# Eight stages of a gated 4-layer block, run by halves of the batch with the next stage's head beside the present loop

## The chip, the cores and the metric

One core of one Trainium2 chip. The metric is the device time of one launch in microseconds (us), as the median of 3 runs. The engines are TensorE (PE in the rows: matmuls, with PEld for its weight loads), VectorE (DVE), ScalarE (ACT), GpSimd (POOL) and SyncE (SP), which issues the DMAs. Each engine works through its own instruction list in order, and they wait for each other on semaphores.

## The reference, cut to what matters

Four layers over x of 4 batches x 256 tokens x 256 features, fp32 throughout. Each layer adds a gated mixer and then a gated feed-forward part, both of the layer norm of x:

```python
x = x + tanh(g_xattn[0]) * mamba(ctx, layernorm(x))       # "mamba": 256 channels x 16 states, scan over 256 tokens
x = x + tanh(g_ffn[0])   * swiglu(layernorm(x))           # "dense": 704 hidden features
x = x + tanh(g_xattn[1]) * attention(layernorm(x), ctx)   # "attention1": 16 heads of 128, rmsnorm of q and k
x = x + tanh(g_ffn[1])   * experts(layernorm(x))          # "m1": 16 experts + a shared one, top 4, 128 hidden each
x = x + tanh(g_xattn[2]) * attention(layernorm(x), ctx)   # "attention2": 16 heads of 16, two softmaxes over 240 + 16 keys
x = x + tanh(g_ffn[2])   * experts(layernorm(x))          # "m2": 8 experts, top 2
x = x + tanh(g_xattn[3]) * quantised(layernorm(x), fside, ctx)  # two int8-like linears per batch, scales from maxima
x = x + tanh(g_ffn[3])   * chosen(layernorm(x))           # top 64 tokens of each batch through a 1024-wide MLP

# in quantised, for each batch and each of the two linears:
s = sqrt(max(amax_x, EPS) / max(amax_w, EPS)); xs, ws = x / s, w * s
x_scale = max(abs(xs), axis=-1) / 127; x_q = clip(round(xs / x_scale))   # the same for w
out = x_q @ w_q.T * x_scale * w_scale.T
```

Nothing in any stage mixes batches, so batches 0 and 1 can be anywhere in the chain while 2 and 3 are elsewhere.

## The kernel before

x stays in the scratchpad as `X`, 8 tiles of 128 tokens (two tiles a batch, four a half of the batch). The whole is one launch with all eight stages in a row. Every engine has a hand-written function for every stage (`mamba_pe`, `dense_pe`, `attention1_pe`, `moe_pe`, ... and the same with `_act`, `_dve`, `_pool`, `_sp`), and `tensor_program`, `scalar_program`, `vector_program` and `gpsimd_program` call them one after the other. There is no planner: the order in which the code is written is the order on each engine, and a table of semaphore counts only turns events ("xT_a", "a1_N", ...) into numbers.

Each stage has a head and a loop. The head is: `norm_dve` (L219) writes (x - mean) / deviation to `xn`; the deviation is a `pow` on POOL (L212); `turn_pe` (L232) transposes the eight tiles of `xn` into PSUM; `turned_act` (L243, L245) and `turned_dve` (L251) copy the result to `xT`. Then come a stage's own first steps: the first projections of attention1 (K L854, Q L851, Wv times Wo "joined" L863, normalised on DVE in L1065 and turned in L872), the router of the experts (L1202) with its top-k on DVE (L1267 to L1301), and for attention2 all of its Q, K and V (L1431 to L1474, turned over in L1462) and the layout steps of DVE and ACT. The loops are:
- dense: for each half of the tokens 6 chunks of gate and up (L735), then for each of 8 tiles the down product (L746).
- attention1: heads outside, 4 batches inside, 64 units of scores L883, maxima L1073, exp L1002, transposes of the probabilities L894, attend L904 (into `Z`, copied by DVE in L1089), result L915 and the addition to X in L1099. The first half of a head's projections stands in one unit and the second in the next; their squares are summed by DVE (L1056), POOL takes the root (L1147), DVE normalises the whole head (L1065), and PE turns it in four groups of 4 transposes spread over the next units.
- m1 and m2: experts outside, the two halves of the tokens inside: gate and up L1215 into PSUM banks 0 to 3, silu L1258, product L1319, down L1227, addition L1330. m1 is 34 such steps and m2 is 16; an expert's weights are loaded once.
- attention2: 32 units of scores L1493, transposes L1506, attend L1522 and output L1531 to L1552.
- quantised: all four batches at once in operations of 2048 columns (L1913, L2060 to L2074), then the matmuls L1995 and L2003, twice; DVE finds the largest values and POOL takes roots.
- chosen: logits L2193, eight rounds of MAX8 and MATCH_REPLACE8 (L2282, L2285) for all four batches together, ranks by scans (L2287 to L2297), then gather L2207, W1 L2223, W2 L2233 and scatter L2245; `finish_sp` stores X in two DMAs.

The next stage's head starts when the last addition of the present one is made: a function for one stage names events of the stage before as its start.

## Time and profile before

| what | value |
| --- | --- |
| time, median of 3 runs | 1220.26 us (1217.33 to 1221.8) |
| the profiled execution: its own time | 1222.57 us |
| its span in the trace | 1221.3 us |
| PE busy | 1044.7 us, 86% of the span, 4734 instructions |
| DVE busy | 756.3 us, 62% |
| ACT busy | 477.0 us, 39% |
| POOL busy | 214.4 us, 18% |
| chain that ended last | PE 71%, DVE 9%, issue 5%, POOL 3%, ACT 2% |
| DMA | 30.60 MB, mean 25 GB/s |

The span is the stretch of the trace from the first to the last instruction; 1.3 us of the execution's own time lie outside it. The busy share is an average over eight stages. The chain is followed back from the last instruction to what released each step, so the 71% of PE in it says where the end is set, and the rest of it is spread over the stage heads and the tail. Per instruction, an fp32 matmul stands in the trace as two records (x16 in the trace is x8 in the program).

### The profile page before, as it was taken

The page shows a single profiled execution, that of the slowest core. Times are in us where ns is not written, and L with a number is a line of the kernel's source. Part 1 is how long each engine was busy: PE and PEld are TensorE (multiplying, and loading weights), DVE is VectorE, ACT ScalarE, POOL GpSimd, SP SyncE. Part 2 cuts the span into 40 slices and gives each one's busy share as a digit, 9 for nine tenths or more (in the row PEclk, how much of TensorE's full clock was granted, in tenths as well). Part 3 has the DMA queues.
Part 4 walks back from the last instruction along what each step waited for, and adds up shares of the span by engine and source line. Part 5 has one row for each costly group of instructions (what it writes and reads, how often), then busy time and mean ns, then how long its engine had stood idle before and what let it go on. Part 6 is the DMA issues. An engine that isn't in the chain of part 4 may idle for free.

```text
span 1221.3 us, 13887 instructions
## 1 busy us (share of the span) xinstructions
PE 1044.7 (86%) x4734; PEld 721.3 (59%) x4734; DVE 756.3 (62%) x1778; ACT 477.0 (39%) x1149; POOL 214.4 (18%) x193
## 2 busy tenths in 40 slices
PE   5777778977999999999899999986999979983438
PEld 1222323556989898989765555565666655553316
DVE  5889993125576767676854444476777755457573
ACT  3554441115666666666411111134655531113401
POOL 2455560012121211111100000032011100002100
PEclk9887798988999999999979999986999988995568
DMA  3000002010000000000011111000000021100010
GB/s 125 0 1 1 1 0 78 0 43 13 27 17 24 23 18 26 14 27 1 32 43 39 39 39 39 27 1 1 1 1 1 1 76 50 39 26 1 1 69 35
DMA packets 10287, 30.60 MB, mean 25 GB/s; under 512 B 1756, under 2 KB 2662, under 8 KB 9576
## 3 DMA queue, kind: packets, MB, share of 16 engines
q1 hardware_dynamic: 9208, 27.84, 6.8%
q10 hardware_dynamic: 1008, 1.86, 0.4%
q8 instruction: 38, 0.62, 0.2%
q14 instruction: 33, 0.27, 0.1%
HBM read 28.65 MB, written 1.05 MB: 24 GB/s over the span
## 4 chain that ended last, share of the span: by engine, by line
PE 71%; DVE 9%; issue 5%; POOL 3%; ACT 2%; DMA 0%; DVEq 0%; POOLq 0%; ACTq 0%; SPq 0%
PE psum L1215 14%; PE psum L1227 7%; PE psum L1493 5%; PE psum L851 5%; PE psum L915 4%; PE psum L904 4%; PE psum L883 4%; PE psum L735 4%; PE psum L872 3%; PE psum L854 2%; PE psum L894 2%; PE psum L1522 2%; PE psum L1506 2%; POOL arena L353 2%; PE psum L746 2%
## 5 line engine op out<-in xcount | busy, mean ns | idle before, releaser
L1215 PE MATMUL psum<-xT,arena 128*128 128x512 f32 x400 | 184.3, 605 | 0.0
L1215 PEld LDWEIGHTS psum<-xT,arena 128*128 128x128 f32 x400 | 77.8, 195 | 77.9 <-issue 75.5
L1258 ACT ACTIVATE arena<-psum 128x512 f32<-128x512 f32 x50 | 29.8, 597 | 217.5 <-PE psum L1215 217.5
L1319 DVE TENSOR_TENSOR arena<-psum,arena 128x512 f32<-128x512 f32 x50 | 34.5, 691 | 118.4 <-PE psum L1215 118.3
L1147 POOL TENSOR_TENSOR arena<-arena,mhalf 128x8 f32<-128x8 f32 x32 | 53.3, 1664 | 270.9 <-DVE arena L1059 270.9
L411 PE MATMUL psum<-arena,ident 128*128 128x512 f32 x128 | 77.7, 703 | 22.8 <-POOL arena L353 22.4
L353 POOL TENSOR_TENSOR arena<-arena 128x512 f32<-128x512 f32 x64 | 82.4, 1308 | 78.5 <-DVE arena L656 75.8
L1227 PEld LDWEIGHTS psum<-arena 128*128 128x128 f32 x400 | 76.0, 190 | 30.8 <-issue 23.0
L1227 PE MATMUL psum<-arena 128*128 128x256 f32 x400 | 94.2, 379 | 0.0
L1330 DVE SCALAR_TENSOR_TENSOR X<-psum,arena,X 128x256 f32<-128x256 f32 x192 | 83.3, 479 | 7.8 <-PE psum L1227 7.8
L656 DVE TENSOR_TENSOR_SCAN arena<-psum,arena 128x512 f32<-128x512 f32 x64 | 74.5, 1203 | 4.5 <-ACT psum L531 4.2
L1099 DVE SCALAR_TENSOR_TENSOR X<-psum,arena,X 128x256 f32<-128x256 f32 x128 | 55.8, 478 | 33.9 <-PE psum L915 33.9
L1493 PE MATMUL psum<-arena 64*128 64x256 f32 x256 | 69.0, 413 | 9.0 <-DVE arena L1716 8.1
L915 PE MATMUL psum<-arena 128*128 128x256 f32 x256 | 66.0, 380 | 1.3 <-DVE X L1099 1.3
L883 PE MATMUL psum<-arena 128*128 128x256 f32 x256 | 66.5, 384 | 0.0
L904 PE MATMUL psum<-arena 128*128 128x256 f32 x256 | 65.9, 380 | 0.0
L212 POOL TENSOR_TENSOR rstd<-rstd,mhalf 128x4 f32<-128x4 f32 x16 | 17.3, 1081 | 276.2 <-DVE rstd L205 276.1
L1493 PEld LDWEIGHTS psum<-arena 64*128 64x128 f32 x256 | 48.5, 199 | 27.9 <-issue 19.9
L851 PE MATMUL psum<-arena,xT 128*128 128x128 f32 x512 | 62.6, 275 | 1.5 <-ACT arena L977 1.3
L1002 ACT ACTIVATE arena<-psum,arena 128x256 f32<-128x256 f32 x128 | 59.9, 478 | 9.9 <-DVE arena L1076 9.9
L1089 DVE COPY arena<-psum 128x256 f32<-128x256 f32 x64 | 26.8, 419 | 58.2 <-PE psum L904 58.2
L851 PEld LDWEIGHTS psum<-arena,xT 128*128 128x128 f32 x512 | 59.7, 192 | 1.9 <-issue 1.4
(277 smaller groups left out, 1992.3 us busy)
## 6 DMA issues: line engine op xcount, KB each, us to landing
arena<-in_moe SPq DMA_DIRECT2D x25, 384.0 KB, 3.1
arena<-in_w SPq DMA_DIRECT2D x16, 384.0 KB, 3.1
arena<-in_w SPq DMA_DIRECT2D x2, 1024.0 KB, 6.4
arena<-in_gu SPq DMA_DIRECT2D x1, 1280.0 KB, 5.9
...
```

Of the source, the lines that this page charges most:

```text
L353: nc.gpsimd.tensor_tensor(m.HC[:, v, :], m.Hs[:, v, :], m.Cs[:, s % 2, :], ALU.mult).then_inc(*tick("HC", s, c))
L411: nc.tensor.matmul(bank[m.bank_Y[h][c]], k.ident[:, :], m.HC[:, 2 * (s % 2) + c, :], start=False, stop=n == NSTATE - 1).then_inc(*tick("y_ ...
L656: nc.vector.tensor_tensor_scan(m.Hs[:, 2 * (s % 2) + c, :], bank[m.bank_dA[c]], m.dBu[:, c, :], 0.0, ALU.mult, ALU.add).then_inc(*tick("sc ...
L851: mm = nc.tensor.matmul(bank[b][:, j * P:(j + 1) * P], k.xT[:, c, t * P:(t + 1) * P], m.W[:, p, c * P:(c + 1) * P], start=c == 0, stop=c = ...
L883: mm = nc.tensor.matmul(bank[w][:, j * S:(j + 1) * S], m.Q[:, p, b * S + j * P:b * S + (j + 1) * P], m.K[:, p, b * S:(b + 1) * S], start=T ...
L904: mm = nc.tensor.matmul(bank[4][:, 0:S], m.ctok[:, 2 * b + c, :], m.PT[:, w, c, :], start=c == 0, stop=c == 1)
L915: mm = nc.tensor.matmul(bank[5][:, j * D:(j + 1) * D], m.Z[:, w, j * P:(j + 1) * P], m.M[:, h % 2, :], start=True, stop=True)
L1002: e = nc.scalar.activation(m.Pr[:, w, j, :], bank[w][:, j * S:(j + 1) * S], ACT.Exp, bias=m.nb[:, w, j:j + 1], scale=m.SCALE, accum_out=m. ...
L1215: mm = nc.tensor.matmul(bank[b], m.W[:, slot, which, c * P:(c + 1) * P], k.xT[:, c, cols], start=c == 0, stop=c == DC - 1)
L1227: mm = nc.tensor.matmul(bank[b][:, j % 2 * D:(j % 2 + 1) * D], m.H[:, r, j * P:(j + 1) * P], m.W[:, slot, 2, :], start=True, stop=True)
L1330: nc.vector.scalar_tensor_tensor(k.X[:, t, :], bank[b][:, j % 2 * D:(j % 2 + 1) * D], w, k.X[:, t, :], ALU.mult, ALU.add).then_inc(*tick(" ...
L1493: mm = nc.tensor.matmul(bank[2 * u + e][:, j * S:(j + 1) * S], m.Qb[r:r + 64, h % 4, c, j * P:(j + 1) * P], m.Kb[r:r + 64, c, :], start=Tr ...
```

## The change

Every stage's function takes a half `h`, or loops over its halves outside and heads or experts inside. So the second half's head can be done beside the first half's loop, and the next stage's first head beside the second half's loop. The head of a stage is now a Python generator (`head_pe`, `attention1_head_pe`, `moe_head_pe`, `attention2_head_pe`, `quantised_pe`, `chosen_pe` and the same for the other engines); the loop calls `step(beside)` once per unit, which emits the generator's next piece there, and `rest(beside)` emits what is left. A piece writes to PSUM banks that are given by `beside_...`: 6 and 7 beside dense and attention1, 4 and 5 beside attention2, and beside the experts `pair_of(i)`, which are two of the four gate/up banks of that loop. For m2 a unit has four such points instead of one. The two last stages run as `both(quantised half 1, chosen half 0)`, one piece of each in turn, and then chosen half 1 alone.

What goes with it:
- In attention1 the loop is 32 passes of (half, head) with 2 units (batches) each. Pass N + 2 is projected in pass N (K and Q, 4 tiles each), normalised in the odd unit, and turned with all 8 transposes in the first unit of the next pass. The joined product of all 16 heads is kept (`M`, now 16 slots); a head's weights are loaded twice.
- The experts' weights are loaded once per half (34 loads in m1, 16 in m2) into 3 slots instead of 2.
- The scratch region (`ARENA`) grows from 34304 to 42240 fp32 numbers per partition, so dense's weights have a place of their own and are loaded at the start.
- In attention2's head the root is taken by POOL (`pow`) and not by ACT's Sqrt.
- `xT` is copied for both halves by ACT and DVE, one chunk of features each.

The core of the diff:

```diff
+def step(beside):
+    next(beside, None)
+def rest(beside):
+    for _ in beside:
+        pass
...
-def dense_pe(k, m):
+def dense_pe(k, m, h, beside):
...
-    turn_pe(k, "d", 1)
-    n = 0
-    for h in range(2):
...
+            k.free[b] = [(("d_silu", "d_mul")[which], n)]
+        step(beside)
     pe.wait_ge(*at("down_in"))
-    for t in range(NT):
-        b = t % 4
+    for t in range(HT * h, HT * h + HT):
+        b = 4 + t % 2
...
+        step(beside)
+    rest(beside)
...
+def attention1_head_pe(k, m):
+    mamba_left(k, k.pe)
+    a1_joined_pe(k, m, 0)
+    yield
+    yield
+    turn_pe(k, "a1", 0, (6, 7))
+    yield
+    for N in range(2):
+        for q in range(2):
+            a1_project_pe(k, m, N, q)
+        yield
+    a1_joined_pe(k, m, 1)
+    yield
+    a1_turn_pe(k, m, 0)
+    yield
...
+    for u in range(m.UNITS):
+        N, first = u // 2, u % 2 == 0
+        if u + 1 < m.UNITS:
+            scores(u + 1)
+        if first and N + 1 < m.PASSES:
+            a1_turn_pe(k, m, N + 1)
+        transposed(u)
+        if first and N + 2 < m.PASSES:
+            a1_project_pe(k, m, N + 2, 0)
+        elif not first and N + 2 < m.NH:
+            a1_joined_pe(k, m, N + 2)
...
-    def gate_up(st):
-        slot, h = st // 2 % 2, st % 2
+    def gate_up(st):
+        slot, h, w = st % m.SLOTS, st // m.total, st % 2
...
     for st in range(m.steps):
+        if st + 1 == m.total:
+            rest(beside[0])
         if st + 1 < m.steps:
             gate_up(st + 1)
         down(st)
+        step(beside[st // m.total])
...
+def both(*parts):
+    parts = list(parts)
+    while parts:
+        parts = [p for p in parts if next(p, parts) is not parts]
+        yield
...
 def tensor_program(k, st):
     mamba_pe(k, st.mamba)
-    dense_pe(k, st.dense)
-    attention1_pe(k, st.attention1)
-    moe_pe(k, st.moe1)
-    attention2_pe(k, st.attention2)
-    moe_pe(k, st.moe2)
-    quantised_pe(k, st.quantised)
-    chosen_pe(k, st.chosen)
+    dense_pe(k, st.dense, 0, head_pe(k, "d", 1, beside_dense(0)))
+    dense_pe(k, st.dense, 1, attention1_head_pe(k, st.attention1))
+    attention1_pe(k, st.attention1, (head_pe(k, "a1", 1, beside_attention1(0)),
+                                     later(2, moe_head_pe(k, st.moe1, 0, beside_attention1))))
+    moe_pe(k, st.moe1, (moe_head_pe(k, st.moe1, 1, beside_first_experts),
+                        attention2_head_pe(k, st.attention2, 0, beside_second_experts)))
+    attention2_pe(k, st.attention2, (attention2_head_pe(k, st.attention2, 1, beside_attention2),
+                                     later(4, moe_head_pe(k, st.moe2, 0, beside_attention2))))
+    moe_pe(k, st.moe2, (moe_head_pe(k, st.moe2, 1, beside_points),
+                        quantised_pe(k, st.quantised, 0, beside_points)), 4)
+    rest(both(quantised_pe(k, st.quantised, 1, beside_chosen), chosen_pe(k, st.chosen, 0, beside_quantised)))
+    rest(chosen_pe(k, st.chosen, 1, beside_quantised))
```

TensorE's list in the middle of attention1, before: a bit more than one unit, with its share of the transposes that turn the next head (L872) in groups of four.

```order
L851 MATMUL psum<-arena,xT 128x128 x8
L904 MATMUL psum<-arena 128x256 x2
L915 MATMUL psum<-arena 128x256 x2
L883 MATMUL psum<-arena 128x256 x2
L872 MATMUL psum<-ident,arena 128x128 x4
L894 MATMUL psum<-ident,arena 128x128 x4
L872 MATMUL psum<-ident,arena 128x128 x4
L904 MATMUL psum<-arena 128x256 x2
```

The same place after, one pass of two units: turn L929, transposes of the probabilities L1073, K L908, attend L1082, Q L905, result L1093, scores L1062, joined L918.

```order
L929 MATMUL psum<-ident,arena 128x128 x8
L1073 MATMUL psum<-ident,arena 128x128 x4
L908 MATMUL psum<-arena,cT 128x128 x4
L1082 MATMUL psum<-arena 128x256 x2
L905 MATMUL psum<-arena,xT 128x128 x8
L1093 MATMUL psum<-arena 128x256 x2
L1062 MATMUL psum<-arena 128x256 x2
L1073 MATMUL psum<-ident,arena 128x128 x4
L918 MATMUL psum<-arena 128x256
L1082 MATMUL psum<-arena 128x256 x2
L1093 MATMUL psum<-arena 128x256 x2
L1062 MATMUL psum<-arena 128x256 x2
```

From one turn to the next there is now one projection (K and Q) in the pass and between the last Q and the next turn stand 11 matmuls and 4 transposes; the two projections before were a unit apart and their turns came in four groups over the two units behind them.

VectorE's list at the same place, after: the sums of the squares (L970, L972), the maxima of the scores, the copy of Z (L1185), the normalisation (L978) and the additions (L1194).

```order
L1194 SCALAR_TENSOR_TENSOR X<-psum,arena,X 128x256 x2
L970 TENSOR_REDUCE arena<-arena 128x8
L972 TENSOR_SCALAR arena<-arena 128x8
L1170 TENSOR_REDUCE arena<-psum 128x2
L1173 TENSOR_SCALAR arena<-arena 128x2
L1179 RECIPROCAL arena<-arena 128x2
L1185 COPY arena<-psum 128x256
L978 TENSOR_TENSOR arena<-arena 128x1024
L1194 SCALAR_TENSOR_TENSOR X<-psum,arena,X 128x256 x2
```

Before, the same nine rows occurred, and then for the second half of the head the sums again; a head's normalisation covered 2 x 512 columns twice.

TensorE's list in the second half of m2, after: between the experts' matmuls (L1395, L1409) stand the turns of x and the pieces of quantised half 0 (transposes L2187, first product L2196, second L2244).

```order
L1395 MATMUL psum<-xT,arena 128x512 x4
L1409 MATMUL psum<-arena 128x256 x2
L2187 MATMUL psum<-ident,arena 128x128 x8
L1409 MATMUL psum<-arena 128x256 x2
L1395 MATMUL psum<-xT,arena 128x512 x4
L1409 MATMUL psum<-arena 128x256 x4
L2196 MATMUL psum<-arena 128x128 x8
L1395 MATMUL psum<-xT,arena 128x512 x4
L2196 MATMUL psum<-arena 128x128 x8
```

Before, the same products stood alone behind the last expert.

```order
L1215 MATMUL psum<-xT,arena 128x512 x4
L1227 MATMUL psum<-arena 128x256 x8
L232 MATMUL psum<-ident,xn 128x128 x16
L1966 MATMUL psum<-ident,arena 128x128 x24
L1995 MATMUL psum<-arena 128x128 x32
L2003 MATMUL psum<-arena 128x256 x16
```

Each piece of quantised now waits in TensorE's list for DVE, ACT and POOL, and the experts' matmuls written behind it wait with it.

## Rows read from the trace of the kernel before

**Rows 1.** Windows by stage and head: us, PE PEld DVE ACT POOL, PEclk, DMA share, GB/s
```profile
183.20:190.60 7.40, 1.93 (x10) 1.62 (x10) 5.27 (x15) 0.00 (x0) 2.71 (x4) 0.71 0.59 216
190.60:257.60 67.00, 66.95 (x193) 34.27 (x192) 15.05 (x32) 8.82 (x13) 6.04 (x8) 0.98 0.03 12
257.60:286.70 29.10, 15.62 (x83) 13.68 (x84) 10.44 (x24) 9.81 (x17) 6.15 (x4) 0.74 0.18 59
286.70:605.20 318.50, 315.06 (x2015) 281.91 (x2014) 209.67 (x483) 204.02 (x517) 50.08 (x31) 1.00 0.06 17
605.20:619.50 14.30, 10.76 (x50) 9.70 (x49) 6.00 (x18) 1.86 (x4) 2.96 (x4) 0.53 0.37 131
619.50:796.90 177.40, 177.40 (x545) 103.96 (x545) 89.17 (x208) 22.06 (x37) 0.00 (x0) 0.99 0.11 34
796.90:846.70 49.80, 34.54 (x150) 28.25 (x150) 34.56 (x90) 18.88 (x43) 20.00 (x22) 0.78 0.00 0
846.70:999.10 152.40, 142.88 (x832) 98.12 (x832) 105.36 (x386) 83.03 (x319) 19.24 (x25) 0.96 0.00 1
999.10:1010.20 11.10, 7.68 (x50) 6.92 (x49) 5.31 (x17) 1.86 (x4) 1.29 (x2) 0.79 0.80 305
1010.20:1095.70 85.50, 85.50 (x257) 49.60 (x257) 45.30 (x118) 11.27 (x20) 0.00 (x0) 0.97 0.09 29
1095.70:1169.90 74.20, 26.01 (x137) 20.94 (x136) 52.24 (x118) 24.66 (x37) 12.96 (x10) 0.56 0.00 1
1169.90:1221.30 51.40, 33.47 (x154) 26.25 (x154) 24.38 (x69) 6.03 (x12) 1.72 (x3) 0.80 0.16 62
```

**Rows 2.** The chain that ended last, in attention1: start us, us, what
```profile
295.83 1.79 PE psum L851 x16
...
577.20 1.79 PE psum L851 x16
```

**Rows 3.** Timeline of one head in attention1: start, us, engine line op xcount [idle before]
```profile
309.38 0.60 PE L894 MATMUL psum<-ident,arena 128*128 128x128 f32 x4
309.81 1.95 PE L851 MATMUL psum<-arena,xT 128*128 128x128 f32 x16
311.60 1.03 PE L904 MATMUL psum<-arena 128*128 128x256 f32 x4
313.36 1.03 PE L915 MATMUL psum<-arena 128*128 128x256 f32 x4
315.22 1.21 DVE L1056 TENSOR_REDUCE arena<-arena 128x8 f32<-128x1024 f32 x1
...
320.64 1.21 DVE L1056 TENSOR_REDUCE arena<-arena 128x8 f32<-128x1024 f32 x1
322.13 1.64 POOL L1147 TENSOR_TENSOR arena<-arena,mhalf 128x8 f32<-128x8 f32 x1 [3.78 <-DVE arena L1059]
323.80 1.23 DVE L1065 TENSOR_TENSOR arena<-arena 128x1024 f32<-128x1024 f32 x1 [0.56 <-POOL arena L1147]
325.08 0.66 PE L872 MATMUL psum<-ident,arena 128*128 128x128 f32 x4
```

**Rows 4.** Timeline around the start and end of an experts loop (619 and 1086 us)
```profile
619.95 1.28 ACT L187 ACT_TABLE_LOAD   x1
621.24 0.20 ACT L187 ACTIVATE idle<-idle 128x1 f32<-128x1 f32 x1
...
1087.17 0.69 DVE L1319 TENSOR_TENSOR arena<-psum,arena 128x512 f32<-128x512 f32 x1 [2.56 <-PE psum L1215]
1088.04 1.74 DVE L1330 SCALAR_TENSOR_TENSOR X<-psum,arena,X 128x256 f32<-128x256 f32 x4 [0.17 <-PE psum L1227]
```

**Rows 5.** Timeline of quantised at 1115 us: POOL beside VectorE
```profile
1115.02 4.50 POOL L1913 TENSOR_TENSOR arena<-arena 128x2048 f32<-128x2048 f32 x1 [5.42 <-ACT arena L2022]
1116.81 2.74 DVE L2062 TENSOR_SCALAR arena<-arena 128x8 f32<-128x8 f32 x1
```

**Rows 6.** Timeline of chosen: first and last of the eight rounds
```profile
1179.60 0.42 DVE L2282 MAX8 arena<-arena 4x8 f32<-4x256 f32 x1
...
1186.77 0.34 DVE L2287 TENSOR_SCALAR arena<-arena 4x256 f32<-4x256 f32 x1
```

More of the change, by code:

```diff
@@ L839, in attention1_pe @@
[L839 to L867 removed]
+        self.rs, self.ri = k.place(4, 2), k.place(4, 2)
@@ L949, in attention1_pe @@
         if u >= 1:
             attend(u - 1)
-        if follow and b == 0:
-            project(h, 0, 1)
-        elif follow and b == 3:
-            turn(h, 1, 1)
+        if first and N + 2 < m.PASSES:
+            a1_project_pe(k, m, N + 2, 1)
         if u >= 2:
             result(u - 2)
-    attend(NU - 1)
-    result(NU - 2)
-    result(NU - 1)
-def attention1_act(k, m):
+        step(beside[u // 32])
+    attend(m.UNITS - 1)
+    result(m.UNITS - 2)
+    result(m.UNITS - 1)
+    rest(beside[1])
@@ L1218, in gate_up @@
             k.free[b] = [(("e_silu", "e_mul")[which], tag, st)]
+            if st and points > 1:
+                step(beside[(st - 1) // m.total])
     def down(st):
-        r, slot, h = st % 4, st // 2 % 2, st % 2
+        r, slot, w = st % 4, st % m.SLOTS, st % 2
         pe.wait_ge(*at("e_mul", tag, st))
-        for j in range(4):
-            b = 4 + 2 * h + j // 2
+        for j in range(HT):
+            b = 4 + 2 * w + j // 2
             if j % 2 == 0:
@@ L1306, in moe_dve @@
-def moe_dve(k, m, nxt, aside):
+        nc.scalar.activation(m.G[:, r, :], bank[2 * w], ACT.Silu).then_inc(*tick("e_silu", tag, st))
+    table_act(k, ACT.Silu, tag)
+    silu(0)
+    for st in range(m.steps):
+        if st + 1 == m.total:
+            rest(beside[0])
+        if st + 1 < m.steps:
+            if points > 1:
+                step(beside[st // m.total])
+            silu(st + 1)
+            if points > 1:
+                step(beside[st // m.total])
+        if points > 1:
+            step(beside[st // m.total])
+        step(beside[st // m.total])
@@ L1467, in attention2_pe @@
-    for b in range(B):
-        qb = 4 + b % 4
-        xT_wait(k, pe, "a2", b // 2)
+        nc.tensor.matmul(bank[vb][:, D:], second[0], m.W[:, 4, :], start=True, stop=True).then_inc(*tick("a2_v", b))
+        k.free[vb] = [("a2_V", b)]
+        yield
+    v2 = pair(5)[0]
+    k.bank_ready(v2)
+    for i, b in enumerate(two):
+        mm = nc.tensor.matmul(bank[v2][:, i * D:(i + 1) * D], k.sets[:, 1, b, :], m.W[:, 5, :], start=True, stop=True)
+    mm.then_inc(*tick("a2_v2", h))
+    k.free[v2] = [("a2_V2", h)]
@@ L1573, in attention2_pe @@
             attend(s)
+        step(beside[s // 16])
     turned(B - 1)
@@ new lines, in chosen_pe @@
+    mm.then_inc(*tick("c_RT_ps", h))
+    k.free[b0] = [("c_RT", h, 1)]
+    yield
+    yield
+    one, two = pair(1)
+    k.bank_ready(one)
+    pe.wait_ge(*at("c_sel", h))
+    for c in range(DC):
+        for j in range(HT):
+            mm = nc.tensor.matmul(bank[one][:, c * P:(c + 1) * P], k.xn[:, HT * h + j, c * P:(c + 1) * P],
+                                  v["sel"][:, j, :], start=j == 0, stop=j == HT - 1)
+    mm.then_inc(*tick("c_xg_ps", h))
+    k.free[one] = [("c_xg", h)]
+    k.bank_ready(two)
@@ new lines, in chosen_pe @@
+    for j in range(HT):
+        mm = nc.tensor.transpose(bank[two][:, j * P:(j + 1) * P], v["sel"][:, j, :], k.ident[:, :])
+    mm.then_inc(*tick("c_selT_ps", h))
+    k.free[two] = [("c_selT", h)]
+    yield
+    pe.wait_ge(*at("c_xg", h))
+    pe.wait_ge(*at("c_w1"))
+    for i in range(2):
+        b0 = pair(0)[i]
+        k.bank_ready(b0)
+        for f in range(4 * i, 4 * i + 4):
+            for c in range(DC):
+                mm = nc.tensor.matmul(bank[b0][:, f % 4 * P:(f % 4 + 1) * P], m.W1[:, c, f, :], v["xg"][:, c, :],
+                                      start=c == 0, stop=c == DC - 1)
+        mm.then_inc(*tick("c_h_ps", h, i))
+        k.free[b0] = [("c_gelu", h, 4 * i + 3)]
```

2075 lines of the change are left out of this document (1137 added, 938 removed), and 2 rows, old and new, of the table SHARED.

## The prediction

> **What bounds the kernel now.** I read the busy shares first, then the windows cut at the stages, then the chain that ended last, and last the timeline of one head. The windows [rows 1] show two kinds of stretch. In the loops TensorE is all but full at full clock: dense 66.95 of 67.0 us, attention1 315.06 of 318.5, m1 177.40 of 177.4, m2 85.50 of 85.5, attention2 142.88 of 152.4. In the heads and the tail it is not, and its granted clock is low: 7.4, 29.1, 14.3, 49.8 and 11.1 us of heads at clocks of 0.71, 0.74, 0.53, 0.78 and 0.79, and 74.2 and 51.4 us of quantised and chosen at 0.56 and 0.80. The heads are 111.7 us, the tail 125.6 us; the change can win only there, and pays in the loops. A clock of 0.5 is TensorE's lower level of 1.2 GHz, 1.0 its level of 2.4 GHz.
>
> **The change part by part.** Work on TensorE in a head is its busy time times its clock, since beside a loop it runs at full clock. All numbers are against the span of 1221.3 us.
>
> 1. *Dense's head.* Window of 7.4 us gone. A copy of the turned x (about 0.7) goes to VectorE, which bounds the scan loop, and eight transposes (0.9) stand beside dense: -7.4 + 0.7 + 0.9 = **-5.8**.
>
> 2. *Attention1's head.* 29.1 us gone; its 15.62 x 0.74 = 11.6 us of TensorE work is halved for the first half of the batch but K, Q and the joined product of two passes stay: I take 8.9 us of it beside dense. Before each half's down products PE waits for the last silu, product and their latencies, 0.95 twice, and the first transposes wait for the first half's statistics and exponentials, 2.4: -29.1 + 8.9 + 1.9 + 2.4 = **-15.9**.
>
> 3. *Attention1's loop.* The chain gives 14 heads in 281.4 us, 20.1 a head [rows 2], so 10.05 for half a head, what one pass is now. TensorE's work in a pass is 9.85: matmuls of 128 columns 107 ns a record, of 256 columns 215 ns [rows 3], and the order counts turn 0.87, transposes 0.43, K 0.89, attend 0.87, Q 1.79 (together 4.85), and between Q and the next turn 5.0. But the turn of pass N + 2 waits for the normalisation of what was projected a pass ago. From result to the start of the sums 1.86 (313.36 to 315.22), from sums to the turn 4.44 (320.64 to 325.08: sums 1.21, POOL 1.64, normalise 1.23 and the steps between) [rows 3]: 6.30, against 5.0 of PE work. Pass = 4.85 + 6.30 = 11.15, 1.1 more than before. Before, two projections were apart and the root was taken once a head, far ahead of its turn. 30 passes: +33, and 2 for the pieces of the next heads: **+35**. Bounds: nothing lost if VectorE and POOL come sooner than in these rows (work 9.85 < 10.05, so -6), and +50 if the addition of the unit delays the sums each time by 0.5.
>
> 4. *m1's head.* 14.3 us gone and 1.9 of a cold start behind it: **-16.2**. Its second half beside m1 has 10.76 x 0.53 / 2 = 2.9 of work, and two waits for banks: **+5**.
>
> 5. *Attention2's head.* 49.8 us become 10.2 (last additions and statistics 3.1, fetch by VectorE 3.4, maxima 1.7, exponentials 2.0, by the timeline's steps): **-39.6**. Half of 34.54 x 0.78 = 26.9, less the first scores, 12.0, goes beside m1's second half. The pieces write into the very gate/up banks that the next expert needs, so each turn or projection holds the next gate/up until ACT or VectorE has read it: 0.85 after a turn, up to 2 after the biased ones, together 5.3: **+17.3**. The other half beside attention2, with m2's first head of 2.2: 14.2 and waits of 7, since ACT and VectorE have only 69 and 47 us free of 152.4 [rows 1]: **+21**. Bounds for all waits: 0 if the step's slack (below) takes them, twice if ACT and VectorE serve the loop first.
>
> 6. *m2's head.* 11.1 gone and 2.8 of cold work in and behind it: **-13.9**; its second half beside: **+6**.
>
> 7. *m2's second half with quantised half 0.* An experts step of PE is 85.5 / 16 = 5.34, of VectorE 45.30 / 16 = 2.83 [rows 1]. Eight steps: PE 42.8 + 26.01 x 0.56 / 2 = 7.3, so 50.1; VectorE 22.6 + 26.1 = 48.7. Neither hides the other when each piece waits for an engine and the expert's matmuls stand behind it: + 8. 58 against 42.8: **+16** rounded up.
>
> 8. *The tail.* 125.6 before. Quantised for half a batch pair is 40.5 (its passes of 2048 columns halve, small steps don't), chosen 38 of 51.4, because the rounds of MAX8, 0.42 + 0.08 + 0.40 each and eight of them, have four rows of 256 or two and take 7 us [rows 6] either way. In lockstep: VectorE's own work sum is about 42, one after the other is 78.5; walking the pieces, each step at the longer of its two, gives 61. Then chosen half 1, 38, and 4.5 at the start: 103.5: **-22**. Bounds 42 + 38 + 4.5 and 78.5 + 38 + 4.5.
>
> Sum: -5.8 - 15.9 + 35 - 16.2 + 5 - 39.6 + 17.3 + 21 - 13.9 + 6 + 16 - 22 = -13.1. Span 1208, own time 1209.5 with the 1.3 outside. The profiled execution took 1222.57, 2.3 above the median of 1220.26; taken off, and rounded: **1208 us**.
>
> Edits at nothing: weights loaded twice. The DMAs have 34 GB/s of traffic in m1 and a third slot, with 177 us for 34 loads; attention1's loads have a pass of 10 us each. The larger scratch region costs no time.
>
> **Two rules weighed.** *Table loads.* A load took 1.28 us and the next ACTIVATE began 0.01 later [rows 4]. In m2's first half an Exp now stands between silus: two loads, 2.56. Between gate/up and down, silu 0.60 and product 0.69 have 3.5 of cover, slack 2.2, so 0.4 is exposed, part of the waits above. The Trainium skill, "ScalarE: Activation LUTs", "What ACT_TABLE_LOAD costs", adds a drain of 1380 ns to each 1283 ns load: by it the pair is 5.3 and 3.1 exposed, the sum 3 us higher. This trace shows no such drain. *POOL beside VectorE.* A VectorE operation of 8 columns took 2.74 us beside a POOL operation of 4.50 [rows 5]. Quantised half 0 has half of 12.96 us of POOL, now beside the experts' VectorE work [rows 1]. If that work is blocked by it, term 7 gains up to 6.5. The Trainium skill, "GPSIMD Engine Reference", "Key points", limits the contention to VectorE instructions in a 2-port mode or with two SBUF inputs; the additions read PSUM and one SBUF tensor [rows 4], and by that the gain is 0. I take 0, and the 6.5 goes into the range.
>
> **The rivals.**
> - *A. Attention1's chain is not late.* ACT and VectorE have a tenth less to do per unit of the pass, the sums start right after Q and the wait at the turn is under 0.1. Then term 3 is -6 to -9, the time 1164. For it: PE waited only 3.4 us in the whole loop before. Against: 6.30 against 5.0 by rows with the same order on VectorE.
> - *B. The pieces cost double (slower).* In m1, attention2 and m2 each piece waits for engines that serve the loop, and the waits (2.1 + 5.3 + 7 + 3 + 8 = 25) double, and the lockstep tail runs near the sum of the parts (75 for 61): with half of that margin 14 and 18 of the waits, +32: 1240. Place: the second halves of m1 and m2 and the tail. It decides from 15 us more than in the sum. For: a bank of the loop is lent out. Against: VectorE is at half load in m1 (89.17 of 177.4).
> - *C. The clock falls in attention1.* PE now rests about 1.3 us in every pass. In the heads a PE at 54 to 69% of the time got 0.74 to 0.78, attention2's 94% got 0.96 [rows 1]; if 88% gets 0.9, a pass loses a tenth of its 4.85 on the chain, 15 us, and at 0.82 30: 1238.
> - *D. The pieces' waits are hidden.* All 23 us of terms 4 to 7: 1185.
>
> **How the numbers follow.** Forecast 0.47, own range 1192 to 1224; A 0.15; D 0.10; B 0.16; C 0.12. Same is within 0.5% (1214 to 1226), about what a measurement of this kernel can tell. Faster: 0.30 of the forecast, A and D, 0.55. Same: 0.11 + 0.03 + 0.02 = 0.16. Slower: 0.06 + 0.13 + 0.10 = 0.29. The range 1165 to 1242 leaves half of A and some of B and C outside, under 0.2.
>
> **What would show it.** The windows of after, cut at the stages: attention1's loop at 350 to 357 us; the turn (L929) with an idle time of about 1.3 us released by the normalisation (L978); no window of over 5 us at a low clock ahead of dense, m1 and m2; a gap of about 10 us at attention2's start; m2's second half about 58 us; from its end 103. Wrong would be: a turn that doesn't wait (A), a clock under 0.95 in attention1 (C), a gate/up (L1395) waiting over 2 us on a piece again and again (B), attention2's head still 30 us or more.

## The result, and the profile after

| | before | changed |
| --- | --- | --- |
| median | 1218.8 us (1216.45 to 1221.8, 4 runs on the same chip) | 1237.64 us (1236.35 to 1243.13, 4 runs) |
| ratio | | 1.0162, 95% interval 1.0121 to 1.0203 |
| span of the profiled execution | 1221.3 us | 1235.0 us |

The change makes the kernel 1.6% slower. Faster was forecast, at 1208 us; the measured time lies in the stated range (1165 to 1242), but on the other side of the kernel before. Differences between stages are read below from one profiled execution of each kernel.

The page of the changed kernel, its busy shares and the clock over the span:

```profile
PE 1043.3 (84%) x4768; PEld 711.2 (58%) x4768; DVE 765.8 (62%) x1858; ACT 476.1 (39%) x1146; POOL 258.4 (21%) x206
...
PEclk9878899999999999999999999997989899998566
```

PE's busy time is all but the same as before (1044.7). What is new is POOL: 258.4 us against 214.4, the eight roots of attention2's head (43.4 us), and the chain of the page gives it 9% where it had 3%. The weights that are loaded twice raise the DMA traffic from 30.60 to 46.73 MB; PE waits for none of it.

The windows of the changed kernel, cut at the first matmul of each loop (columns as in [rows 1]): dense, attention1, m1, the gap ahead of attention2, attention2, m2's first half, m2's second half, quantised half 1 with chosen half 0, chosen half 1.

```profile
179.70:255.60 75.90, 74.67 (x270) 42.51 (x268) 26.61 (x57) 17.40 (x28) 11.30 (x11) 1.00 0.09 28
255.60:623.60 368.00, 326.51 (x2053) 286.63 (x2053) 217.48 (x523) 207.59 (x521) 51.89 (x34) 1.00 0.12 37
623.60:828.00 204.40, 196.11 (x637) 117.73 (x636) 105.33 (x242) 28.80 (x48) 36.28 (x23) 0.98 0.20 60
828.00:832.00 4.00, 0.00 (x0) 0.03 (x1) 3.86 (x16) 0.00 (x0) 0.78 (x1) 0.77 0.11 17
832.00:1021.50 189.50, 173.00 (x936) 121.36 (x937) 123.00 (x448) 93.94 (x342) 47.71 (x36) 0.91 0.02 7
1021.50:1076.00 54.50, 53.62 (x172) 30.65 (x171) 28.69 (x85) 9.35 (x14) 1.31 (x2) 0.97 0.32 106
1076.00:1127.30 51.30, 43.71 (x180) 27.07 (x178) 39.56 (x93) 15.18 (x26) 6.36 (x8) 0.97 0.13 39
1127.30:1192.00 64.70, 31.92 (x162) 24.32 (x162) 45.72 (x130) 16.53 (x31) 8.39 (x8) 0.66 0.11 41
1192.00:1235.00 43.00, 20.46 (x94) 15.80 (x94) 21.47 (x64) 3.24 (x10) 1.27 (x2) 0.64 0.03 13
```

From the first matmul of each stage's loop to that of the next, in all kernels of this study (a head stands in the stage ahead of it where it isn't done beside a loop; m2 ends with its last down product). "Start" is everything ahead of dense's first matmul; none of the variants touches the scan there, and it came between 178.3 and 184.0 us.

| us | start | dense | attention1 | m1 | attention2 | m2 | tail | span |
| --- | --- | --- | --- | --- | --- | --- | --- | --- |
| before | 190.6 | 96.1 | 332.8 | 216.9 | 173.8 | 85.6 | 125.5 | 1221.3 |
| changed | 179.7 | 75.9 | 368.0 | 208.4 | 189.5 | 105.8 | 107.7 | 1235.0 |
| e1_turn_later | 181.5 | 75.9 | 338.6 | 208.4 | 189.1 | 105.8 | 108.3 | 1207.5 |
| e2_over_later | 181.0 | 75.9 | 368.0 | 204.6 | 185.4 | 106.4 | 108.6 | 1229.9 |
| e3_tail_serial | 184.0 | 75.9 | 368.1 | 206.6 | 192.3 | 105.9 | 120.2 | 1253.0 |
| e4_piece_first | 183.0 | 75.9 | 368.0 | 200.9 | 192.4 | 105.3 | 107.5 | 1233.0 |
| e5_no_root | 181.9 | 75.9 | 348.8 | 208.4 | 192.3 | 105.9 | 108.0 | 1221.2 |
| e6_q0_alone | 178.3 | 75.9 | 367.9 | 208.4 | 189.5 | 88.8 | 149.3 | 1258.1 |
| e7_root_on_act | 179.8 | 75.9 | 368.0 | 204.6 | 186.0 | 105.9 | 108.0 | 1228.2 |
| best2 | 181.2 | 76.0 | 334.6 | 195.4 | 180.9 | 105.8 | 105.6 | 1179.5 |

So the heads went, as meant: 31.1 us up to attention1, 8.5 in m1, 17.8 in the tail. Attention1 took 35.2 of it back, attention2 15.7, and m2 20.2.

**The wait in attention1.** The timeline of one pass in the changed kernel (columns as in [rows 3]):

```profile
398.17 1.06 PE L929 MATMUL psum<-ident,arena 128*128 128x128 f32 x8 [1.04 <-DVE arena L978]
...
398.84 1.26 ACT L959 ACTIVATE arena<-psum,cols 128x512 f32<-128x512 f32 x2 [1.94 <-PE psum L929]
...
399.07 0.60 PE L1073 MATMUL psum<-ident,arena 128*128 128x128 f32 x4
...
399.67 1.13 PE L908 MATMUL psum<-arena,cT 128*128 128x128 f32 x8
...
401.50 1.95 PE L905 MATMUL psum<-arena,xT 128*128 128x128 f32 x16
...
403.28 1.03 PE L1093 MATMUL psum<-arena 128*128 128x256 f32 x4
...
404.35 0.88 DVE L1194 SCALAR_TENSOR_TENSOR X<-psum,arena,X 128x256 f32<-128x256 f32 x2 [2.23 <-PE psum L1093]
...
405.14 1.21 DVE L970 TENSOR_REDUCE arena<-arena 128x8 f32<-128x1024 f32 x1
...
406.64 1.64 POOL L987 TENSOR_TENSOR arena<-arena,mhalf 128x8 f32<-128x8 f32 x1 [9.87 <-DVE arena L972]
...
408.31 1.23 DVE L978 TENSOR_TENSOR arena<-arena 128x1024 f32<-128x1024 f32 x1 [0.56 <-POOL arena L987]
...
409.68 1.06 PE L929 MATMUL psum<-ident,arena 128*128 128x128 f32 x8 [1.04 <-DVE arena L978]
```

From turn to turn 409.68 - 398.17 = 11.51 us, and the turn waits each time for the normalisation, 1.04 us; 1.48 in the second half of the batch, where no joined product stands in between. Over the whole loop PE waited 38.2 us on L978, 28 times. From Q's end (403.28) to the turn are 6.40 us, of which PE works 5.36. Before, the same way was longer than the chain. Q of one half of a head:

```profile
315.52 1.95 PE L851 MATMUL psum<-arena,xT 128*128 128x128 f32 x16
```

The group behind it starts at 317.31, and this half's turn at 325.08 [rows 3], 7.77 us later, with PE at work on other things all the while.

The granted clock of the loop rounds to 1.00. It fell to 0.50 once, from 270.4 to 273.8 us, behind the longest of these waits; the second longest was followed by a clock of 1.00:

```profile
269.25 1.06 PE L929 MATMUL psum<-ident,arena 128*128 128x128 f32 x8 [2.39 <-DVE arena L978]
...
456.49 1.06 PE L929 MATMUL psum<-ident,arena 128*128 128x128 f32 x8 [2.26 <-DVE arena L978]
```

In e3 and e4 below, whose attention1 is the same code, it was the other way round: no fall behind the wait of 2.39 us, and 3.4 us at 0.50 just behind the start of the turn that had waited 2.26. The length of a wait alone does not tell whether the clock falls.

**The wait for POOL in attention2's head.** The timeline of POOL and PE there, in the changed kernel:

```profile
878.00 5.42 POOL L1749 TENSOR_TENSOR arena<-arena,mhalf 128x32 f32<-128x32 f32 x1
...
884.82 1.99 PE L1800 MATMUL psum<-arena 64*128 64x256 f32 x8
...
886.50 5.43 POOL L1749 TENSOR_TENSOR arena<-arena,mhalf 128x32 f32<-128x32 f32 x1 [0.25 <-DVE arena L1689]
...
892.01 1.06 POOL L1751 TENSOR_TENSOR arena<-arena 128x512 f32<-128x512 f32 x1
...
893.03 5.43 POOL L1749 TENSOR_TENSOR arena<-arena,mhalf 128x32 f32<-128x32 f32 x1
...
899.64 1.97 PE L1631 MATMUL psum<-ident,arena 128*128 128x128 f32 x8 [5.00 <-POOL arena L1751]
...
901.54 3.78 PE L1800 MATMUL psum<-arena 64*128 64x256 f32 x8
```

POOL takes 5.43 us for a root of 128x32, eight times, where ScalarE's Sqrt stood before. The turned-over piece waits 5.00 us for POOL, and the scores behind it take 3.78 us where such a group takes 1.99: the granted clock is 0.50 from 898.5 to 908.7 us, its lower level of 1.2 GHz. Beside m1 the same piece waited 2.41 us, with 3.4 us at the lower clock behind it.

### The profile page after: what moved, and what is told of

Same layout as the page of the kernel before. It is cut to its first block, busy times and chain, and to the rows that moved or that the text cites. A ratio compares the mean times of both kernels' runs of the same rounds, so it can differ in the third digit from the quotient of the medians.

```text
span 1235.0 us, 14154 instructions
## 1 busy us (share of the span) xinstructions
PE 1043.3 (84%) x4768; PEld 711.2 (58%) x4768; DVE 765.8 (62%) x1858; ACT 476.1 (39%) x1146; POOL 258.4 (21%) x206
## 2 busy tenths in 40 slices
DMA packets 16192, 46.73 MB, mean 38 GB/s; under 512 B 2412, under 2 KB 3318, under 8 KB 15480
## 4 chain that ended last, share of the span: by engine, by line
PE 45%; issue 26%; DVE 10%; POOL 9%; ACT 1%; POOLq 0%; DVEq 0%; ACTq 0%
PE psum L1395 13%; PE psum L1409 6%; PE psum L1800 5%; POOL arena L987 4%; PE psum L766 3%; POOL arena L392 3%; PE psum L1829 2%; PE psum L1813 2%; PE psum L777 2%; POOL arena L1749 2%; PE psum L250 1%; DVE X L1476 1%; PE psum L449 1%; PE psum L1859 1%; DVE stats L214 1%
## 5 line engine op out<-in xcount | busy, mean ns | idle before, releaser
L1395 PE MATMUL psum<-xT,arena 128*128 128x512 f32 x400 | 185.0, 607 | 8.3 <-DVE arena L1566 1.9
L1395 PEld LDWEIGHTS psum<-xT,arena 128*128 128x128 f32 x400 | 76.6, 194 | 88.8 <-issue 86.8
L1194 DVE SCALAR_TENSOR_TENSOR X<-psum,arena,X 128x256 f32<-128x256 f32 x128 | 55.9, 478 | 67.6 <-PE psum L1093 67.6
L1409 PE MATMUL psum<-arena 128*128 128x256 f32 x400 | 96.1, 382 | 0.0
L1409 PEld LDWEIGHTS psum<-arena 128*128 128x128 f32 x400 | 75.8, 192 | 29.2 <-issue 21.5
L1476 DVE SCALAR_TENSOR_TENSOR X<-psum,arena,X 128x256 f32<-128x256 f32 x192 | 83.6, 478 | 8.6 <-PE psum L1409 8.1
L1800 PE MATMUL psum<-arena 64*128 64x256 f32 x256 | 72.0, 428 | 4.0 <-DVE arena L1946 4.0
L1093 PE MATMUL psum<-arena 128*128 128x256 f32 x256 | 65.9, 380 | 1.2 <-DVE X L1194 1.1
L1082 PE MATMUL psum<-arena 128*128 128x256 f32 x256 | 66.4, 382 | 0.0
L929 PE MATMUL psum<-ident,arena 128*128 128x128 f32 x256 | 34.0, 276 | 38.2 <-DVE arena L978 38.2
L1062 PE MATMUL psum<-arena 128*128 128x256 f32 x256 | 65.7, 380 | 0.0
L959 ACT ACTIVATE arena<-psum,cols 128x512 f32<-128x512 f32 x64 | 40.5, 684 | 60.0 <-PE psum L929 60.0
L905 PEld LDWEIGHTS psum<-arena,xT 128*128 128x128 f32 x512 | 62.0, 192 | 1.5
```

Source lines behind the costliest of these rows:

```text
L905: mm = nc.tensor.matmul(bank[b][:, j * P:(j + 1) * P], k.xT[:, c, t * P:(t + 1) * P], m.W[:, p, c * P:(c + 1) * P], start=c == 0, stop=c = ...
L1062: mm = nc.tensor.matmul(bank[w][:, j * S:(j + 1) * S], m.Q[:, N % 2, i * S + j * P:i * S + (j + 1) * P], m.K[:, N % 2, i * S:(i + 1) * S], ...
L1082: mm = nc.tensor.matmul(bank[4][:, 0:S], m.ctok[:, 2 * m.batch(u) + c, :], m.PT[:, u % 2, c, :], start=c == 0, stop=c == 1)
L1093: mm = nc.tensor.matmul(bank[5][:, j * D:(j + 1) * D], m.Z[:, u % 2, j * P:(j + 1) * P], m.M[:, h, :], start=True, stop=True)
L1395: mm = nc.tensor.matmul(bank[b], m.W[:, slot, which, c * P:(c + 1) * P], k.xT[:, c, cols], start=c == 0, stop=c == DC - 1)
L1409: mm = nc.tensor.matmul(bank[b][:, j % 2 * D:(j % 2 + 1) * D], m.H[:, r, j * P:(j + 1) * P], m.W[:, slot, 2, :], start=True, stop=True)
```

## The experiments

**e1_turn_later: attention1's turn gets the time that its chain needs.** The projection of pass N + 2 comes ahead of the turn of pass N + 1, whose normalisation now stands in the same unit; ScalarE copies the turned heads last. One reordering on three engines, with the same work.

```diff
 # TensorE
-        if first and N + 1 < m.PASSES:
-            a1_turn_pe(k, m, N + 1)
         transposed(u)
         if first and N + 2 < m.PASSES:
             a1_project_pe(k, m, N + 2, 0)
+            a1_project_pe(k, m, N + 2, 1)
...
             attend(u - 1)
-        if first and N + 2 < m.PASSES:
-            a1_project_pe(k, m, N + 2, 1)
+        if first and N + 1 < m.PASSES:
+            a1_turn_pe(k, m, N + 1)
 # VectorE
         inverse(u)
+        if first and 2 <= N + 1 < m.PASSES:
+            a1_normalise_dve(k, m, N + 1)
         if u >= 1:
             attended(u - 1)
-        if not first and N + 2 < m.PASSES:
-            a1_normalise_dve(k, m, N + 2)
```

> One part of the changed kernel is altered: in attention1's loop the pass N + 2 is projected at the start of an even unit, and the turn of pass N + 1 comes behind the attend of that unit, with its normalisation on VectorE in the same even unit and no longer in the odd unit before; ScalarE copies the turned heads last. Amount of work unchanged. Theory (the chain from Q over squares, sums, root and normalisation to the turn is the pass): the turn gets almost a whole pass between a projection and its turn, TensorE's work of 9.85 us plus about 0.5 for a bank that ScalarE frees, so the pass falls from 11.51 to 10.0 to 10.4 us, attention1's loop from 368 to 325 to 336, the whole from 1237.6 to 1195 to 1206 us. Rival (TensorE is slowed by the two-unit passes themselves, more waits of the pieces, or by the clock): the pass stays above 11.2 and the time above 1230.

Measured: 1208.06 us, ratio to before 0.9906 (0.9886 to 0.9927). Attention1 338.6 in place of 368.0; no other stage behind the start moved by more than 0.6 us. The time is 2 us above the expected range, the stage 2.6. The timeline of e1:

```profile
403.92 1.12 PE L929 MATMUL psum<-ident,arena 128*128 128x128 f32 x8
404.87 1.03 PE L1093 MATMUL psum<-arena 128*128 128x256 f32 x4
405.96 1.10 PE L1062 MATMUL psum<-arena 128*128 128x256 f32 x4
```

The turn waits for nothing, and the next one is at 414.35: a pass of 10.43 us, 10.17 in the second half of the batch. The scores still wait about 0.2 us for the turned heads. The old order cost 29.6 us, more than the 18.8 by which the changed kernel was slower: with it mended, the changed kernel is 0.9% faster than the one before. It does not give all of attention1 back: 338.6 us stand against 318.5 of the loop before [rows 1], with the pieces of two heads in it.

**e5_no_root: which part of the chain?** POOL's root left out; the attention's values are others.

```diff
 def a1_normalise_dve(k, m, N):
-    k.dve.wait_ge(*k.s.at("a1_rr", N))
+    k.dve.wait_ge(*k.s.at("a1_var", N))
...
 def a1_root_pool(k, m, N):
-    p = N % 2
-    k.pool.wait_ge(*k.s.at("a1_var", N))
...
-    k.nc.gpsimd.tensor_tensor(m.rr[:, p], m.ss[:, p], k.mhalf[:, 0:8].rearrange("p (q t) -> p q t", q=2),
-                              ALU.pow).then_inc(*k.s.tick("a1_rr", N))
+    pass
```

> The changed kernel without POOL's root in attention1 (32 operations of 1.64 us left out; VectorE multiplies by the mean square itself, so the attention's values are others). Order of all else unchanged. Theory (the turn waits for a chain of sums, root, normalisation): without the root the chain is about 2.2 us shorter, more than the 1.04 to 1.48 us that the turn waited, so the wait goes altogether and the pass is TensorE's own work, 10.0 to 10.2 us in place of 11.51; the whole 1195 to 1205 us. Rival (the turn waits for VectorE's queue, not for the root): the pass above 11 us.

Measured: 1222.46 us, one run; attention1 348.8, a pass of 10.85 us, between what the theory and the rival said. The expectation was too strong: the wait fell from 1.04 to 0.38 us (in the second half of the batch from 1.48 to 0.82) and stayed. The timeline of e5 shows who holds the turn now:

```profile
400.67 0.17 DVE L1166 TENSOR_SCALAR arena<-arena 128x2 f32<-128x2 f32 x1
...
400.83 0.40 DVE L1178 COPY arena<-psum 128x256 f32<-128x256 f32 x1
...
401.15 1.21 DVE L976 TENSOR_TENSOR arena<-arena 128x1024 f32<-128x1024 f32 x1
...
402.51 1.06 PE L929 MATMUL psum<-ident,arena 128*128 128x128 f32 x8 [0.38 <-DVE arena L976]
```

The normalisation waits in VectorE's list behind the maxima and the copy of Z of that unit. So leaving the root out takes 0.66 of the 1.04 us, and then the queue holds the turn for the other 0.38. Only e1, which moves the turn and the normalisation, takes both.

**e7_root_on_act: the root of attention2's head as it was.**

```diff
+    def root(q):
+        for b in two:
+            v = m.va[:, 2 * q + b % 2, :]
+            act.wait_ge(*at("a2_va", q, b))
+            nc.scalar.activation(v, v, ACT.Sqrt).then_inc(*tick("a2_rt", q, b))
...
+        nc.vector.reciprocal(v, v).then_inc(*tick("a2_va", q, b))
...
-            nc.gpsimd.tensor_tensor(root, root, k.mhalf[:, 0:2 * NH], ALU.pow).then_inc(*tick("a2_rt", q, b))
```

> One part of the changed kernel is undone: in attention2's head the root of the variances is taken by ScalarE's Sqrt with VectorE's reciprocal, as before the change, and no longer by POOL's pow, eight operations of 5.43 us. Theory (POOL's queue is what the turned-over pieces and the loop's own fetches wait for): both waits of 2.4 and 5.0 us and the slow clock behind each go, m1 with attention2 is 8 to 14 us shorter, less up to 3 for the table loads among silus and exponentials; 1224 to 1232 us. Rival (the table loads expose as much as POOL's roots did): 1235 to 1242.

Measured: 1227.03 us (1220.15 to 1229.92), ratio 1.0052 (1.0032 to 1.0072); m1 204.6 (from 208.4) and attention2 186.0 (from 189.5), 7.3 us together by the table, a little under the 8 to 14 expected, while the median lies in the expected range. In m1 the loads of ScalarE's function tables are there and cost nothing that PE waits for. The timeline of e7, in m1:

```profile
779.75 1.28 ACT L1653 ACT_TABLE_LOAD   x1
...
781.04 0.35 ACT L1653 ACTIVATE arena<-arena 128x32 f32<-128x32 f32 x2
...
781.35 2.08 POOL L1759 TENSOR_TENSOR arena<-arena 128x512 f32<-128x512 f32 x2 [11.70 <-ACT arena L1653]
...
781.41 1.28 ACT L1436 ACT_TABLE_LOAD   x1
...
789.74 1.04 PE L1631 MATMUL psum<-ident,arena 128*128 128x128 f32 x8
```

Two loads of 1.28 us and two roots that take 0.35 together replace two roots of 5.43, and the turned-over piece (L1631) waits for nothing. In attention2 its wait of 5.00 us is gone too, but PE waits 2.4 us there in three places for a copy of VectorE (L2013) where it waited 0.58, and the granted clock stays at 0.90: the slow stretch behind 898.5 went, one at 963 us grew from 6.8 to 13.7. Whether the table loads have a part in these is not shown. The root starts 0.01 us after the load's end, as the ACTIVATE in [rows 4] did.

**e2_over_later: the same wait, given time in another way.**

```diff
     yield
     yield
-    for q, slot in ((0, 8), (1, 9)):
+    yield
+    yield
+    for q, slot in ((0, 10), (1, 11)):
```

> One part of the changed kernel is altered: in attention2's head the two pieces that turn K and Q over (transposes of the normalised rows) come two units later in the loop beside which they stand; POOL's normalisation has two units more. Theory (a piece on TensorE waits for POOL's root and product, 2.41 us in m1 and 5.00 in attention2, and the clock is at half for a few us behind each): both waits go, the whole is 9 to 14 us faster than the changed kernel, 1224 to 1229 us. Rival (the pieces cost by their banks and their own work): within 3 us of the changed kernel, 1235 to 1240.

Measured: 1231.17 us (1225.15 to 1232.15), ratio 1.0083 (1.0055 to 1.0112). That is 2 us above the expected range. In m1 the wait went (204.6, as in e7). In attention2 it came back in another place. The timeline of e2, POOL and PE:

```profile
890.55 5.43 POOL L1755 TENSOR_TENSOR arena<-arena,mhalf 128x32 f32<-128x32 f32 x1
...
898.41 1.26 POOL L2075 TENSOR_TENSOR arena<-arena 128x512 f32<-128x512 f32 x1
...
899.72 1.11 PE L1856 MATMUL psum<-ident,arena 128*128 128x128 f32 x4 [6.61 <-POOL arena L2075]
```

POOL was still at the roots (L1755) when the loop wanted its own additions (L2072, L2075) from it: the output's transposes waited 6.61 us in place of the turned-over piece's 5.00. Even so attention2 was 4.1 us shorter (185.4, at a granted clock of 0.92 in place of 0.91), so in these two stages e2 gave 7.9 us and e7 7.3. A later piece hides a latency; with a full queue the wait goes to the queue's next user, and what it costs there is another matter.

**e4_piece_first: the down product as cover.** Beside m1 only.

```diff
             gate_up(st + 1)
+        if points == 1:
+            step(beside[st // m.total])
         down(st)
-        step(beside[st // m.total])
+        if points > 1:
+            step(beside[st // m.total])
 # VectorE: the same around add(st)
```

> One part of the changed kernel is altered: beside m1 the piece of a head is put ahead of the unit's down product on TensorE and ahead of the unit's additions on VectorE, instead of behind both; nothing else. Theory (a piece holds the banks that the next gate and up need, and TensorE waits 0.8 to 1.9 us on each): the down product now covers these waits, m1 is 3 to 8 us shorter, 1230 to 1235 us. Rival (the waits come from long chains of POOL and VectorE, not from the order): less than 2 us, 1236 to 1240, or slower because VectorE's additions wait behind a piece.

Measured: 1232.05 us (1229.43 to 1235.07), ratio 1.0103 (1.0073 to 1.0134). m1 200.9 us in place of 208.4: the waits were of the order, each gate/up standing right behind the piece that holds its banks. Six waits of 0.41 to 1.89 us, 5.7 together, became one of 0.43. The turned-over piece, now earlier, waits longer for POOL than the 2.41 us of the changed kernel. The timeline of e4:

```profile
786.63 1.50 PE L1637 MATMUL psum<-ident,arena 128*128 128x128 f32 x8 [3.56 <-POOL arena L1757]
```

Attention2, which the edit doesn't touch, was 2.9 longer here, as it was in two others of the runs (192.3); in these three its granted clock was 0.88 to 0.89, in the changed kernel 0.91.

**e6_q0_alone and e3_tail_serial: what the other halves of the interleaving are worth.**

```diff
 # e6, the same on every engine
     moe_pe(k, st.moe2, (moe_head_pe(k, st.moe2, 1, beside_points),
-                        quantised_pe(k, st.quantised, 0, beside_points)), 4)
+                        nothing()), 4)
+    rest(quantised_pe(k, st.quantised, 0, beside_chosen))
 # e3
-    rest(both(quantised_pe(k, st.quantised, 1, beside_chosen), chosen_pe(k, st.chosen, 0, beside_quantised)))
+    rest(quantised_pe(k, st.quantised, 1, beside_chosen))
+    rest(chosen_pe(k, st.chosen, 0, beside_quantised))
```

> One part of the changed kernel is undone: quantised half 0 no longer stands beside m2's second half but runs alone behind it, ahead of the lockstep of quantised half 1 and chosen half 0. Theory (m2's second half took 51 us with it, about 42 without, and quantised half 0 alone takes about 38 to 40): 27 to 33 us slower than the changed kernel, 1264 to 1271 us. Rival (the pieces beside m2 only lengthen it by as much as they take alone, as in the heads of attention2): 1240 to 1250 us.

> One part of the changed kernel is undone: the tail's quantised half 1 runs alone and then chosen half 0, instead of in lockstep; chosen half 1 follows as before. Theory (lockstep covers about 17 us, 61 in place of 78.5): the stretch from m2's end to chosen half 1 becomes 78 instead of 65 us and the whole 1247 to 1255 us. Rival (the lockstep covers little, since both wait for VectorE and each other's pieces): 1237 to 1243.

Measured: e6 1260.54 us (1.0331, 1.0308 to 1.0354), e3 1253.73 us (1.0269, 1.0237 to 1.0301). In e6 m2 is 17.0 us shorter (88.8 for 105.8) and the tail 41.6 longer: quantised half 0 takes 41.6 alone and 17.0 beside m2, a gain of 24.6. In e3 the tail is 12.5 longer (120.2 for 107.7): that much the lockstep covers. Both are gains that the change keeps. E3 came as expected; e6 lost 3 us less than its theory's least, and 10 more than the rival's most.

**best2: the edits together.** e1, with the transposes of the probabilities ahead of the next scores in odd units, and e4 and e7.

```diff
-        if u + 1 < m.UNITS:
+        if first:
             scores(u + 1)
         transposed(u)
+        if not first and u + 1 < m.UNITS:
+            scores(u + 1)
```

> The changed kernel with three edits together: attention1's turn behind the next projection (and in odd units the transposes of the probabilities ahead of the next scores, for the 0.22 us that the scores still waited), the pieces beside m1 ahead of the down product, and the roots of attention2's head on ScalarE. If the three act on different stretches, their gains add: 1237.6 - 29.6 - 6 for the order in the odd units - 5.6 - 8: 1185 to 1195 us. Rival (they overlap: what one frees the other waits for): 1200 or more.

Measured: 1180.75 us (1178.49 to 1180.98, 5 runs), ratio 0.9668 (0.9646 to 0.969), the fastest of all: 4.6% under the changed kernel and 3.3% under the one before. Two turns in it, from its timeline, with the pass between them:

```profile
400.40 1.12 PE L929 MATMUL psum<-ident,arena 128*128 128x128 f32 x8
...
410.56 1.12 PE L929 MATMUL psum<-ident,arena 128*128 128x128 f32 x8
```

Its windows of attention1, m1 (to attention2's first scores) and attention2:

```profile
257.20:591.80 334.60, 322.09 (x2054) 283.94 (x2054) 216.69 (x523) 209.04 (x521) 51.90 (x34) 0.99 0.13 41
591.80:787.20 195.40, 191.00 (x637) 116.35 (x635) 109.31 (x261) 34.53 (x56) 15.30 (x20) 1.00 0.21 63
787.20:968.10 180.90, 168.43 (x937) 117.72 (x938) 124.33 (x452) 99.33 (x350) 26.02 (x32) 0.93 0.02 7
```

The pass is 10.16 us, PE's own work. In m1 one wait of 0.43 us on a piece is left, POOL is busy 15.3 us in place of 36.3, and m1 is 195.4, 1.7 shorter than the sum of e4's 7.5 and e7's 3.8 would give: e4 alone had lengthened the wait for POOL to 3.56 us, and e7's edit takes all of it. The time is 7.6 us under the sum of the edits (1188.4) and under the expected range. Most of that is attention2, 5.1 us shorter than in e7 though nothing else was edited there, at a granted clock of 0.93 in place of 0.90: luck, as far as the runs show.

## Why the prediction was wrong, point by point

By the stages of the table, forecast against measured:

| | forecast | measured | off |
| --- | --- | --- | --- |
| terms 1 and 2, up to attention1's first scores | -21.7 | -31.1 | -9.4 |
| term 3 and m1's head in term 4, attention1 | +18.8 | +35.2 | +16.4 |
| m1's second head, attention2's head in m1 and the gap | -17.3 | -8.5 | +8.8 |
| attention2 with its second head, m2's head gone | +7.1 | +15.7 | +8.6 |
| m2 with its second head and quantised half 0 | +22 | +20.2 | -1.8 |
| term 8, the tail | -22 | -17.8 | +4.2 |
| sum | -13.1 | +13.7 | +26.8 |

The cut is not the same everywhere: the forecast took attention2 from 846.7 us, the table from the first scores at 836.4, so what rows 3 and 4 are off is best read together, 17.4 us. And the 1.9 us of a cold start in term 4 lies in m1's own stretch, so it is missing in row 2 and hidden in row 3.

- **Term 3 is the step that failed most, by its size.** The mechanism held as forecast: the turn waits for the normalisation (L978), the steps from Q to the turn are 6.40 us (6.30 forecast), and the clock stays near 1.00. But I gave the stretch from turn to Q 4.85 us, the sum of PE's records; in the trace it is 403.28 - 398.17 = 5.11. Of the 0.26 more, 0.16 stand ahead of K (L908), whose bank the turned copy (L959) has to empty first. A pass is 11.51, not 11.15; 30 passes make 10.8 us of it. The rest is passes with pieces in them, where turn to turn is 11.8 to 13.8 us. I had put 2 us for all of them; the five long intervals hold 5.3 over 11.51. That the pieces on VectorE delay the sums there is likely, not shown. With this term right the sum would have been +3 us, the time of the kernel before within a fraction of a per cent; the rest of the way to +13.7 is chiefly in the next two points. The term's account of the kernel before was wrong in one thing: the root was taken twice a head there too (32 operations of L1147), and what hid the chain was the 7.77 us from Q to the turn.
- **The root on POOL was never priced.** The change moves attention2's roots from ScalarE to POOL, and the prediction has no term for it, though the row was there: POOL took 1.64 us for 8 elements [rows 3], and these have 32. They take 5.43, eight of them 43 us of a queue, with waits of 2.41 and 5.00 us behind. Undone (e7) they give 7.3 us back, where m1 and attention2 were off by 17.4.
- **The waits for banks (terms 4 and 5) were there, but a wait can cost more than its length.** The bias piece held the gate/up of m1 for 1.89 us. The group that had waited took 5.37 us where it takes 3.60. The timeline of the changed kernel:

```profile
724.26 1.13 PE L1581 MATMUL psum<-arena 2*128 2x256 f32 x4
...
727.27 5.37 PE L1395 MATMUL psum<-xT,arena 128*128 128x512 f32 x8 [1.89 <-DVE arena L1566]
...
734.20 3.60 PE L1395 MATMUL psum<-xT,arena 128*128 128x512 f32 x8
...
739.36 1.04 PE L250 MATMUL psum<-ident,xn 128*128 128x128 f32 x8
...
741.16 3.67 PE L1395 MATMUL psum<-xT,arena 128*128 128x512 f32 x8 [0.77 <-ACT xT L259]
```

  The wait of 1.89 brought 1.77 more, with the granted clock at 0.50 from 727.8 to 731.2; the wait of 0.77 brought none. I had charged the waits at their length alone. Moving the pieces away from the gate/ups (e4) made m1 7.5 us shorter. The gap ahead of attention2 closed to 4.0 us, but the 22 us from its start (828 to 850) ran at a clock of 0.61. The kernel before was as slow there (0.50 in 834 to 846, 0.67 in 846 to 860), so that stretch is no new loss; my 10.2 us reached into it, as if the scores then went on at full clock.
- **Terms 1 and 2 were too small.** Dense is 75.9 us with all of attention1's first head inside, 8.9 over its 67.0 before: that is what term 2 gave for the work alone, and the 1.9 for the drains came to 1.2 within it (two waits ahead of L777). The 2.4 for the first transposes was 1.3 (ahead of L1073) and stands in row 2, behind the first scores. Of the 9.4, 3.4 lie ahead of the transposes of dense's head (182.17 before, 178.78 after), in the scan, whose length varied by 5.7 us between kernels with the same code there: that part is luck.
- **Terms 6 and 7 held by luck, term 8 nearly.** m2's second half took 51.3 us where I said 58, its first 54.5 where 42.8 and term 6's 6 make 48.8; two misses of 6 to 7 us cancel to within 2. The lockstep with the start took 64.7 us (61 + 4.5 forecast), chosen half 1 43.0 (38).
- **The rivals.** A (no wait at the turn, 1164) did not happen; e1 takes the wait away, and the loop is still 20 us longer than before, not 6 shorter. C (the clock falls in attention1) is refuted: 1.00 with PE at 89%. It took the clock from PE's busy share, and [rows 1] spoke against that already: PE was busy 75% of the head of 14.3 us, at a clock of 0.53. D is refuted by the waits. B (the pieces cost double, 1240) came nearest in its mechanism: waits that bring a slow clock behind them, though not in the tail, where it looked for 14 us and found 4, and no gate/up waited over 2 us. Its rule to decide, 15 us more than the sum in the pieces and the tail, was met with 8.8 + 8.6 + 4.2 = 21.6, less the 1.8 of m2. That its time is so near the measured one is luck: the largest miss is attention1's, where B has nothing.
- **The two rules weighed.** The table loads stay at 1.28 us with the next ACTIVATE 0.01 behind, also in e7, which adds eight among silus and exponentials; the drain of 1.38 us that the Trainium skill adds to each ("ScalarE: Activation LUTs", "What ACT_TABLE_LOAD costs") is not in these rows. POOL beside VectorE: m2's second half, with 6.36 us of POOL in it, was 51.3 us, under my 58, and VectorE's additions (L1476) took 476 to 484 ns where POOL worked beside them and 453 to 484 elsewhere, so the 6.5 did not appear; by the Trainium skill's rule ("GPSIMD Engine Reference", "Key points") it was 0, and the trace agrees.
- **Two slips in the sums.** 1209.5 less 2.3 is 1207.2, not 1208, and term 7's 58 - 42.8 is 15.2, rounded up to 16. Neither changes the reading.

What stays open: why the start takes 178 to 184 us from kernel to kernel in code that is the same, and why attention2 was 189 to 192 us in kernels that have the same code there. In both the granted clock goes with it (in the start 0.89 in the changed kernel's 179.7 us and 0.86 in e3's 184.0; in attention2 0.91 at 189.5 and 0.88 to 0.89 at 192.3); why the clock differs is not shown.
